# Layer norms from row sums and ScalarE squares, plain loads for broadcast rows, and two more products in halves, in an eight-core graph network

## What was changed

- The norms of layers 1 and 2 no longer use bn_stats and bn_aggr. The residual step before leaves each row's sum (accum_out), VectorE forms D·x − sum, ScalarE squares it with an accumulated sum, and GpSimd makes (sum · D + eps · D²)^-0.5. The ReLU moves to where the transposed rows are taken out of PSUM. Centring in layer 2 moves from ScalarE to VectorE. The ReLU of layer 0's result moves from attend_out to residual0.
- In layer 0, streams 1 to 3 compute the inverse deviation for both graphs in one step.
- a_rows, b_gcn and b_out are laid out 128 times in memory and loaded by a plain DMA, in place of partition_broadcast.
- support2 and support3 use halves for streams 0, 1 and 2, with two VectorE steps ahead of them and the weights cut by ScalarE and GpSimd.
- The head weights are loaded by ScalarE's queue as its first instruction.
- START has new times, so the order of steps on every engine is new.

```diff
-                sp.dma_start(a_sb[:], a_rows.partition_broadcast(P)).then_inc(s_a, 16)
+                sp.dma_start(a_sb[:], a_rows).then_inc(s_a, 16)
...
-                sp.dma_start(bg_sb[:, 0, :], b_gcn.partition_broadcast(P)).then_inc(s_b_gcn, 16)
+                sp.dma_start(bg_sb[:], b_gcn).then_inc(s_b_gcn, 16)
...
-                sp.dma_start(b3_sb[:, 0, :], b_out.partition_broadcast(P)).then_inc(s_b_out, 16)
+                sp.dma_start(b3_sb[:], b_out).then_inc(s_b_out, 16)
...
+            def scale0_pair(s):
+                pool.wait_ge(s_var[0], pair_of("variance0", s))
+                nc.gpsimd.tensor_tensor(rstd[s][:], meanvar[s][:, :, 1], eps[:], ALU.add).then_inc(s_veps_pair, 1)
+                pool.wait_ge(s_veps_pair, nth("scale0p", s))
+                nc.gpsimd.tensor_tensor(rstd[s][:], rstd[s][:], minus_half[:], ALU.pow).then_inc(s_rstd_pair, 1)
...
-                    pool.wait_ge(s_var[l], nth(f"variance{l}", q))
-                    nc.gpsimd.tensor_tensor(inv_std, meanvar[s][:, g, 1:2], eps[:, 0:1], ALU.add).then_inc(s_veps[l], 1)
+                    pool.wait_ge(s_square[l], nth(f"square{l}", q))
+                    nc.gpsimd.tensor_scalar(inv_std, squares[s][:, g:g + 1], float(D), EPS * D * D, ALU.mult,
+                                            ALU.add).then_inc(s_veps[l], 1)
...
         def _(act):
+            act.dma_start(Wp_sb[:], w_heads).then_inc(s_w_heads, 16)
...
-                                         ACT.Identity).then_inc(s_hT_hi[l], 1)
+                                         ACT.Relu).then_inc(s_hT_hi[l], 1)
...
-            def centre(l):
+            def square(l):
                 def step(q):
                     s, g = divmod(q, PAIR)
-                    act.wait_ge(s_negmean[l], nth(f"negmean{l}", q))
-                    nc.scalar.activation(xn[s][:, g, :], x_res[s][:, g, :], ACT.Relu,
-                                         bias=shift[s][:, g:g + 1]).then_inc(s_norm[l], 1)
+                    act.wait_ge(s_norm[l], nth(f"normalise{l}", q))
+                    nc.scalar.activation(squared[s][:, g, :], xn[s][:, g, :], ACT.Square, scale=1.0 / D,
+                                         accum_out=squares[s][:, g:g + 1]).then_inc(s_square[l], 1)
...
-                    dve.wait_ge(s_var[l], nth(f"variance{l}", q))
-                    nc.vector.tensor_scalar(xn[s][:, g, :], x_res[s][:, g, :], meanvar[s][:, g, 0:1], 0.0,
-                                            ALU.subtract, ALU.max).then_inc(s_norm[l], 1)
+                    done, step_before = ((s_res0, "residual0"), (s_res1, "residual1"))[l - 1]
+                    dve.wait_ge(done, nth(step_before, q))
+                    nc.vector.tensor_scalar(xn[s][:, g, :], x_res[s][:, g, :], float(D), sums[s][:, g:g + 1],
+                                            ALU.mult, ALU.subtract).then_inc(s_norm[l], 1)
...
-                nc.vector.tensor_tensor(x_res[s][:, g, :], bank[s][:, part(g, D)], x_in[s][:, g, :],
-                                        ALU.add).then_inc(s_res0, 1)
+                nc.vector.scalar_tensor_tensor(out=x_res[s][:, g, :], in0=bank[s][:, part(g, D)], scalar=0.0,
+                                               in1=x_in[s][:, g, :], op0=ALU.max, op1=ALU.add,
+                                               accum_out=sums[s][:, g:g + 1]).then_inc(s_res0, 1)
...
+            def conv_hi(l):
+                def step(s):
+                    dve.wait_ge(s_conv[l], nth(f"conv{l + 1}_out", s))
+                    nc.vector.tensor_copy(hT_r[s][0][:], hT[s][:]).then_inc(s_cut_hi[l], 1)
+                return step
+
+            def conv_lo(l):
+                def step(s):
+                    hi, lo = hT_r[s]
+                    dve.wait_ge(s_cut_hi[l], nth(f"conv{l + 1}_hi", s))
+                    nc.vector.tensor_tensor(lo[:], hT[s][:], hi[:].bitcast(f32), ALU.subtract).then_inc(s_cut_lo[l], 1)
+                return step
...
-                    pe.wait_ge(s_w_convs[l + 1], 16)
-                    pe.wait_ge(s_conv[l], nth(f"conv{l + 1}_out", s))
-                    for k in range(KC):
-                        last = mm(bank_of(q)[:, 0:D], hT[s][:, k, part(g, N)], Wc_sb[l + 1][:, k, :], k == 0, k == KC - 1)
+                    if s in (SUPPORT2_HALVES, SUPPORT3_HALVES)[l]:
+                        pe.wait_ge(s_w_lo[f"conv{l + 2}"], 1)
+                        pe.wait_ge(s_cut_lo[l], nth(f"conv{l + 1}_lo", s))
+                        last = by_nodes(bank_of(q)[:, 0:D], q, Wc_r[l + 1], hT_r[s])
+                    else:
+                        pe.wait_ge(s_w_convs[l + 1], 16)
+                        pe.wait_ge(s_conv[l], nth(f"conv{l + 1}_out", s))
+                        for k in range(KC):
+                            last = mm(bank_of(q)[:, 0:D], hT[s][:, k, part(g, N)], Wc_sb[l + 1][:, k, :], k == 0,
+                                      k == KC - 1)
```

More of the change, by code:

```diff
@@ L21 @@
[L21 to L45, removed]
@@ L70 @@
[L70 to L77, removed]
@@ L86 @@
[L86 to L98, removed]
+    heads_hi=(6.4,),
+    heads_lo=(9.11,),
+    gcn_hi=(13.9,),
+    gcn_lo=(18.59,),
+    att_cols=(21.6,),
+    att_hi=(30.61,),
+    att_lo=(32.91,),
+    conv1_w_hi=(28.21,),
+    conv1_w_lo=(35.5,),
+    conv2_w_hi=(23.14,),
+    conv2_w_lo=(39.07,),
+    conv3_w_hi=(28.99,),
+    conv3_w_lo=(52.35,),
@@ new lines @@
+    bias_less_one=(20.53,),
+    stats0=(3.15, 4.6, 6.49, 6.82, 7.71, 7.38, 11.81, 11.24),
+    variance0=(3.6, 5.05, 7.15, 7.27, 8.16, 8.04, 12.26, 11.7),
+    scale0=(3.82, 5.27),
+    normalise0=(5.16, 6.19, 8.81, 8.51, 9.72, 10.2, 13.81, 14.11),
+    scale0p=(None, 7.49, 8.44, 12.48),
+    transpose0g=(5.62, 6.65),
+    relu0g=(6.14, 7.16),
+    project0g=(6.96, 8.01),
+    project_out=(9.19, 14.42, 15.68, 23.66),
+    transform=(10.07, 16.36, 17.23, 24.88),
+    transform_out=(12.14, 17.43, 19.8, 25.95),
@@ new lines @@
+    to_nodes=(15.92, 19.14, 26.18, 29.12),
+    nodes_out=(16.87, 20.28, 27.37, 32.38),
+    scores=(12.9, 18.09, 22.2, 26.62),
+    mask_scores0=(14.59, 19.32, 23.44, 28.0),
+    tanh0=(17.91, 20.75, 24.96, 34.16),
+    mask_scores1=(15.73, 20.46, 24.58, 29.72),
+    tanh1=(18.85, 21.71, 26.42, 32.86),
+    attend=(21.11, 23.25, 28.02, 35.36),
+    attend_out=(22.66, 24.48, 29.51, 36.59),
+    back=(24.34, 25.74, 30.59, 40.89),
+    residual0=(26.11, 25.72, 26.5, 26.89, 33.25, 31.57, 41.52, 42.27),
@@ new lines @@
+    degrees=(16.87, 12.37, 13.48, 17.2),
+    lap_a=(29.12, 23.53, 22.58, 17.64),
+    adj_mask=(10.02, 12.7, 14.41, 18.13),
+    lap_b=(13.43, 21.18, 19.83, 21.88),
+    lap_c=(30.2, 24.61, 34.92, 31.55),
+    transpose0=(None, 9.28, 11.02, 15.48),
+    relu0=(None, 10.0, 11.66, 16.39),
+    relu0_lo=(None, 10.63, 12.88, 17.52),
+    project=(None, 11.46, 13.95, 19.67),
+    normalise1=(27.76, 27.52, 27.28, 29.48, 34.08, 32.29, 42.03, 43.72),
+    square1=(29.99, 31.13, 27.85, 31.76, 36.0, 33.8, 42.41, 45.94),
@@ new lines @@
+    scale1=(30.78, 32.13, 28.34, 34.15, 36.74, 37.52, 44.98, 46.44),
+    transpose1=(29.65, 31.25, 27.68, 31.03, 34.71, 34.49, 43.33, 44.93),
+    relu1=(30.35, 32.12, 28.73, 31.49, 35.47, 35.74, 44.14, 45.68),
+    relu1_lo=(30.86, 32.53, 29.14, 31.96, 36.01, 37.15, 44.55, 46.62),
+    gcn=(31.47, 33.34, 29.87, 32.62, 36.98, 37.92, 45.15, 48.41),
+    gcn_out=(32.87, 34.32, 31.19, 35.39, 37.92, 38.88, 46.23, 49.89),
+    laplacian=(34.06, 34.93, 32.19, 36.45, 38.64, 39.51, 47.14, 50.61),
+    residual1=(34.95, 36.34, 33.64, 37.48, 39.28, 40.14, 47.99, 51.28),
@@ new lines @@
+    normalise2=(35.77, 36.91, 34.7, 38.31, 39.84, 40.92, 48.77, 52.12),
+    square2=(38.39, 37.29, 35.11, 38.75, 40.24, 41.5, 49.49, 53.96),
+    scale2=(41.86, 38.29, 40.31, 42.63, 41.08, 44.2, 50.86, 55.73),
+    transpose2=(39.29, 37.7, 39.07, 40.67, 41.33, 42.38, 49.16, 52.74),
+    relu2=(39.71, 38.12, 39.98, 41.23, 41.86, 43.52, 49.85, 53.45),
+    relu2_lo=(40.59, 38.55, 41.16, 43.27, 42.94, 43.96, 50.56, 54.73),
+    wh=(41.65, 39.94, 42.6, 45.87, 43.66, 47.68, 51.04, 55.37),
+    wh_out=(42.77, 40.88, 43.78, 46.8, 44.65, 48.62, 52.17, 56.59),
@@ new lines @@
+    spread=(43.55, 41.55, 44.82, 47.57, 47.03, 49.47, 53.39, 57.11),
+    z_out=(44.4, 42.12, 46.3, 48.32, 48.07, 51.92, 53.71, 57.75),
+    logits=(44.89, 42.66, 47.28, 49.61, 50.27, 52.36, 54.12, 59.53),
+    exp=(45.3, 43.13, 47.68, 50.11, 50.77, 52.79, 54.59, 59.94),
+    reciprocal=(45.82, 43.66, 49.01, 50.89, 51.72, 53.63, 55.12, 60.47),
+    normalise_probs=(46.01, 43.84, 49.19, 51.64, 52.0, 53.82, 55.37, 61.5),
+    product=(46.6, 44.39, 49.65, 52.31, 52.96, 54.94, 56.1, 62.25),
+    elu_exp=(47.23, 45.03, 50.5, 53.18, 54.32, 56.95, 57.21, 62.89),
@@ new lines @@
+    elu_relu=(47.66, 45.45, 50.95, 53.69, 55.18, 57.45, 60.53, 63.32),
+    residual2=(48.44, 45.9, 51.78, 54.4, 57.12, 58.11, 60.98, 64.08),
+    stats3=(49.07, 46.95, 53.3, 55.51, 57.78, 58.57, 61.43, 65.58),
+    variance3=(49.52, 47.56, 54.02, 55.96, 59.11, 59.02, 63.65, 66.03),
```

(105 more changed lines are left out.)

71 lines of the change are left out of this document (8 added, 63 removed).

## The computation

```python
# x: (64, 128, 256) f32, adj: (64, 128, 128) of 0 and 1; D = 256
def norm_relu(x):                       # before each of the four layers
    m, v = mean(x, -1), var(x, -1)
    return maximum((x - m) / sqrt(v + 1e-5), 0)

h = norm_relu(x)                        # layer 0: 8 heads of 32
Xp = h @ Wp + bp                        # per head
attn = tanh(A * ((Xp @ C.T) @ Xp.T))
x = x + relu(attn @ Xp)
h = norm_relu(x)                        # layer 1
x = x + (D^-1/2 (A + I) D^-1/2) @ (h @ W + b)
h = norm_relu(x)                        # layer 2
Wh = h @ W
e = leaky_relu(Wh @ a[:256] + (Wh @ a[256:]).T, 0.2)
x = x + elu(softmax(where(A > 0.5, e, -9e15), axis=1) @ Wh)
h = norm_relu(x)                        # layer 3
h = relu(A @ (h @ W1) + b1)
h = relu(A @ (h @ W2) + b2)
x = x + A @ (h @ W3) + b3
```

## Baseline

| what | before |
|---|---|
| time, median of 3 runs | 100.57 us (100.49 to 101.97) |
| the profiled execution | 99.61 us, its span 97.8 us |
| spans of the cores | 94.9 to 97.8 us |
| busy over the span | PE 86.3, PEld 75.5, DVE 64.2, ACT 61.5, POOL 50.0 us |
| chain that ended last | PE 36%, DVE 24%, DMA 13%, SyncE issues 10% |
| granted TensorE clock | 1.00 in every stretch |
| DVE busy in 30:40, 40:50, 50:60 us | 9.88, 9.96, 9.65 us |
| ACT busy in 50:60, 60:70 us | 9.36, 9.14 us |
| PE busy in 60:70, 70:80, 80:90 us | 9.93, 10.00, 10.00 us |
| one centring pass on DVE (L608) | 343 ns |

### Profiler output for the unedited kernel

How to read it: one execution, slowest core, us unless ns; L and a number is a source line. 1 busy time by engine, 2 the same in 40 slices (tenths; PEclk the granted TensorE clock), 3 DMA queues, 4 the chain that set the end, 5 groups by cost and what they waited for, 6 DMA issues and landing times.

```text
span 97.8 us, 2193 instructions; the slowest of 8 cores (94.9 to 97.8 us)
## 1 busy us (share of the span) xinstructions
PE 86.3 (88%) x754; PEld 75.5 (77%) x754; DVE 64.2 (66%) x204; ACT 61.5 (63%) x151; POOL 50.0 (51%) x134
## 2 busy tenths in 40 slices
PE   5948699995179999999999979999999999999980
PEld 5927488873178885888999849797998999899860
DVE  0617799701999999999999998897492440101060
ACT  6014449780469899516659899998588738247410
POOL 3410980195299733979663579956547991000000
DMA  2879989999100000000000000000000030010114
GB/s 63 175 200 297 266 135 50 70 138 336 50 0 7 0 0 7 3 0 3 0 7 0 0 0 0 0 3 7 0 0 0 0 107 0 7 54 19 35 54 161
DMA packets 6154, 5.51 MB, mean 56 GB/s; under 512 B 640, under 2 KB 5376, under 8 KB 6144
## 3 DMA queue, kind: packets, MB, share of 16 engines
q1 hardware_dynamic: 6144, 5.38, 25.2%
HBM read 4.33 MB, written 1.05 MB: 55 GB/s over the span
## 4 chain that ended last, share of the span: by engine, by line
PE 36%; DVE 24%; DMA 13%; SPq 10%; POOL 5%; issue 4%; ACT 3%; DVEq 0%; POOLq 0%
PE score_ps L717 18%; PE bank L717 17%; DMA Wa_sb<-w_att 13%; DVE scores_sb L636 7%; DVE stats L583 3%; SPq L292 3%; SPq L298 2%; DVE hT_r_lo L622 2%; POOL rstd L373 2%; DVE x_res L646 2%; DVE u L655 1%; SPq L289 1%; DVE x_out L700 1%; DVE a_products L569 1%; DVE x_res L661 1%
## 5 line engine op out<-in xcount | busy, mean ns | idle before, releaser
L354 POOL TENSOR_TENSOR rstd<-rstd,minus_half 128x1 f32<-128x1 f32 x24 | 13.8, 577 | 1.9
L490 ACT ACTIVATE scores_sb<-scores_sb 128x1024 f32<-128x1024 f32 x8 | 8.5, 1058 | 2.8 <-DVE scores_sb L636 2.5
L352 POOL TENSOR_TENSOR rstd<-meanvar,eps 128x1 f32<-128x1 f32 x24 | 4.6, 191 | 10.6 <-DVE meanvar L590 10.6
L583 DVE BATCH_NORM_STATS2 stats<-x_res 128x6 f32<-128x256 f32 x24 | 9.7, 416 | 0.1
L636 DVE TENSOR_TENSOR scores_sb<-score_ps,adjT 128x1024 f32<-128x1024 f32 x8 | 9.5, 1210 | 0.0
L717 PE MATMUL bank<-W_sb,hT 128*128 128x256 f32 x32 | 8.1, 382 | 0.0
L717 PE MATMUL score_ps<-W_sb,hT 128*128 128x256 f32 x32 | 7.9, 379 | 0.0
L717 PE MATMUL bank<-hT_r_hi,Wp_r_hi 128*128 128x256 f32 x12 | 3.6, 300 | 3.4 <-DVE hT_r_lo L614 3.3
L717 PEld LDWEIGHTS score_ps<-W_sb,hT 128*128 128x128 f32 x32 | 5.9, 190 | 0.8
L717 PEld LDWEIGHTS bank<-W_sb,hT 128*128 128x128 f32 x32 | 5.8, 190 | 0.7
L700 DVE TENSOR_TENSOR x_out<-score_ps,x_res 128x256 f32<-128x256 f32 x4 | 1.7, 422 | 7.0 <-PE score_ps L717 7.0
(11 more groups left out here) (160 smaller groups left out, 295.0 us busy)
## 6 DMA issues: line engine op xcount, KB each, us to landing
out_x<-x_out SPq DMA_DIRECT2D x8, 128.0 KB, 1.8
x_in<-x SPq DMA_DIRECT2D x3, 256.0 KB, 5.7
W_sb<-w_conv SPq DMA_DIRECT2D x3, 256.0 KB, 12.6
adjT<-adj_t SPq DMA_DIRECT2D x4, 128.0 KB, 6.1
adj_in<-adj SPq DMA_DIRECT2D x4, 128.0 KB, 5.6
x_in<-x SPq DMA_DIRECT2D x2, 128.0 KB, 2.2
Wp_sb<-w_heads SPq DMA_DIRECT2D x1, 256.0 KB, 5.2
Wg_sb<-w_gcn SPq DMA_DIRECT2D x1, 256.0 KB, 5.5
```

The costliest lines, as they stand in the source:

```text
L352: nc.gpsimd.tensor_tensor(inv_std, meanvar[s][:, g, 1:2], eps[:, 0:1], ALU.add).then_inc(s_veps[l], 1)
L354: nc.gpsimd.tensor_tensor(inv_std, inv_std, minus_half[:, 0:1], ALU.pow).then_inc(s_rstd[l], 1)
L490: nc.scalar.activation(t, t, ACT.Tanh).then_inc(s_tanh[i], 1)
L583: nc.vector.bn_stats(stats[s][:, g, :], x_res[s][:, g, :]).then_inc(s_stats[l], 1)
```

## Expected

It took VectorE's early wait for attention weights, VectorE's work from 30 to 60 us, then TensorE as bounds. Terms of 4.5, 1.5, 1.7, 0.5 and minus 0.7 sum to 7.5 us off 100.57: 93.0 us, between 89.5 and 97.0.

## Timing with the edit

The kernel now needs 5.4% less time.

| | before | after |
|---|---|---|
| time, median | 100.54 us (100.49 to 101.97) | 95.70 us (94.65 to 95.81) |
| ratio after / before | | 0.946, 95% interval 0.936 to 0.957 |
| the profiled execution | 99.61 us, slowest core 97.8 us | 95.81 us, slowest core 94.0 us |
| spans of the cores | 94.9 to 97.8 us | 90.9 to 94.0 us |
| chain that ended last | PE 36%, DVE 24%, DMA 13%, SyncE issues 10% | PE 56%, DVE 18%, POOL 9%, DMA 8% |

The account below looks back on a forecast made before the run.

Parts of the forecast that it names:

- Plain loads: nearly all of the wait goes, 4.5 us: Near the start, plain loads bring the attention weights in several microseconds earlier, removing nearly all of VectorE's wait: 4.5 us.
- The wait of 4.97 us: VectorE standing idle near the start until the attention weights land at 24.02 us, while the broadcast rows load.
- VectorE loses a net 6.7 us of norm work, most of it comes back as waits: 1.5 us: On VectorE, 9.4 us of statistics leave and 8 centring passes arrive; of the net 6.7 us, 1.5 us counts.
- ScalarE gives up 8 passes and takes on 16 squares: minus 0.7 us: ScalarE, already 9.1 to 9.4 of 10 us busy, swaps 8 passes of 0.51 us for 16 similar squares: 0.7 us lost.
- The way to lose that the prediction named: Squares ahead of TensorE's work on ScalarE, later waits, delayed support2 and support3: 102 us; chance of slower 0.04.
- Halves: 1.7 us of 1.9: TensorE-bound tail: 0.71 us a graph against 0.87, 12 graphs and layers save 1.9 us, of which 1.7 is counted.
- Head weights one issue earlier: 0.5 us: In the loads, the head weights issued one place earlier save 0.5 us.

## Review

### Why the prediction was right in direction and range, and wrong in its reasons

The prediction was 93.0 us, 89.5 to 97.0; the kernel takes 95.70 us, 4.8 us less than before, where 7.5 us were forecast.

**The main cause of the measured outcome** is the new norms together with the order of steps made for them. With the loads, the f32 products and the place of the head weights put back as before, the kernel took 96.72 us against 100.63 before on the same chip, 3.9 us of the gain. Neither does it alone:

| ratio to before | old order | new order |
|---|---|---|
| old norms | 1 (with plain loads 0.973) | 1.041 |
| new norms | 0.992 (with plain loads) | 0.965 |

The mechanism shows in VectorE's time up to its last masking of layer 0's scores, mean over the cores, in us:

| kernel | busy before the first masking | busy from first to last | last masking starts | from there to the last sum |
|---|---|---|---|---|
| before | 7.7 | 18.3 | 35.2 | 59.0 |
| plain loads alone | 7.7 | 19.2 | 33.5 | 59.0 |
| new norms, old order, plain loads | 7.7 | 16.6 | 32.4 | 60.9 |
| new norms, new order | 10.0 | 14.4 | 31.9 | 59.0 |
| old norms, new order | 10.4 | 16.8 | 35.4 | 63.8 |

The norms save 2.6 us of work ahead of the last masking, net of what they add (19.2 to 16.6 us), and it comes 1.1 us earlier. The new order saves none there: it moves 2.2 us of other passes ahead of the first masking (7.7 to 10.0 us), which starts 2 us later, and the last one comes 0.5 us earlier, here with the slow loads. What the order is worth lies behind that point. In the old order the new norms lose 1.9 us there (59.0 to 60.9), in the new order nothing. Where it is lost shows on core 4 between 33 and 75 us: in the old order GpSimd waits 7.2 us for ScalarE's squares, in the new one 1.1 us. On the mean core norms and order together bring 3.3 us, all of it ahead of the last masking. The metric gains 3.9 us, since the cores also end closer together: at 93.0 to 94.1 us, before at 94.9 to 97.8.

In both kernels that change only norms or only order, the steps that the other half lacks were put into the order by hand, at one place each. So they show that the two don't add up, not that no old order could serve the new norms. The kernel with both also pairs the inverse deviations of layer 0, which these two do not. That can't carry much of the difference: in the new order without the pairing, and with old norms, the first masking starts 0.6 us later, while the time is 8.1 us longer. The remaining 0.9 us of the gain can't be given to one part: with plain loads and the head weights on ScalarE's queue, but without halves, the kernel took 95.57 us.

**Plain loads: nearly all of the wait goes, 4.5 us.** This is the step that failed. The wait of 4.97 us does go, but it was that of the slowest core. Over the eight cores the same wait took 0.6 to 5.0 us, 2.4 us on the mean; core 4 of the same execution had the shortest,

```profile
DVE a_products L569 <- DMA Wa_sb<-w_att: 0.6, 1, 0.6
```

Plain loads alone in the old kernel gave 3.1 us (97.55 against 100.63 us on that chip); on the mean core the last masking came 1.7 us earlier, since 0.8 us more work then fell between the maskings. In the changed kernel they give nothing that can be measured: with the broadcasts put back it took 95.38 us against 95.70, since its order has VectorE reach the attention columns only at 24.3 us on the slowest core, when the weights have landed; it waits for them on no core. The term was priced in the old order, while the diff also moved the waiting step behind two maskings.

**VectorE loses a net 6.7 us of norm work, most of it comes back as waits: 1.5 us.** This was too low and mis-framed. In the old order they cost about 1.9 us: the ratio rises from 0.973 (0.964 to 0.982) with plain loads alone to 0.992 (0.988 to 0.996), each against the kernel before on its own chip. With the new order, and the slow loads, they bring 3.9 us. The new START was in the diff and got no term. Also mis-sized: a centring pass takes 0.44 us, not 0.34.

**ScalarE gives up 8 passes and takes on 16 squares: minus 0.7 us.** A square with its read takes 0.63 us (426 and 206 ns), not 0.51, and ScalarE's busy time rose from 61.5 to 65.5 us. No run has the price of this alone. The way to lose that the prediction named, squares that stand in front of work others wait for, is what the old order shows: GpSimd waits for them and 1.9 us are lost. The new order avoids it.

**Halves: 1.7 us of 1.9.** The matmuls cost what was forecast, 0.12 us from start to start. Without the halves the part behind the last masking takes 59.1 us against 58.2, so they give 0.9 us there; one place at which the other half is lost is a weight remainder of 1.28 us on GpSimd that stands on the chain near 58.5 us in front of a softmax step. That this accounts for all of the loss was not tested. At the end even the 0.9 us is not seen: the kernel without halves has its last masking 1.1 us earlier, part of it by luck with the clock, and the medians, 95.57 and 95.70 us, do not tell the two apart.

**Head weights one issue earlier: 0.5 us.** As ScalarE's first instruction their load shares the DMA engines with the first rows of x: the first statistics start at 4.3 us on the mean core, and at 3.0 with the head weights back on SyncE's queue. The first masking then starts at 16.6 us against 16.0. In time, 94.48 us on a chip on which the kernel before took 99.97 (0.948) and 95.70 us (0.946) do not tell the two apart, so there is no gain of 0.5 us to be seen. The Trainium skill says in "DMA: Bandwidth & Descriptors", section "Issuing engines are not separate DMA queues", that DMAs from different engines interleave on the same 16 DMA engines and that issuing from several saves only the sequencer's time; the delay of the first statistics, from 3.0 to 4.3 us, agrees with it.

**TensorE's clock** is a loss that the prediction did not have. On core 0 of after, the rows of x for the second stream come late, TensorE has nothing to do from 9 to 11.7 us, and the granted clock then falls to 0.50. Windows of core 0, then of core 5 (busy us and count of PE, PEld, DVE, ACT, POOL; clock; DMA share and GB/s):

```profile
9.00:12.00 3.00, 0.34 (x3) 0.35 (x4) 2.77 (x11) 0.84 (x2) 1.81 (x4) 1.00 0.83 209
12.00:17.00 5.00, 5.00 (x35) 4.44 (x37) 4.93 (x16) 2.49 (x5) 1.60 (x3) 0.66 0.92 216
```

```profile
9.00:12.00 3.00, 2.57 (x18) 2.02 (x17) 2.97 (x9) 1.43 (x3) 0.77 (x1) 1.00 0.92 254
12.00:17.00 5.00, 5.00 (x65) 4.74 (x65) 4.97 (x12) 3.26 (x8) 1.58 (x3) 1.00 0.98 316
```

From 12 to 17 us core 0 has 35 matmul records and core 5 has 65; core 0 ends at 94.0 us, core 5 at 90.9 us. A mean clock of 0.66 over 5 us is 1.7 us of full clock lost; if all of it reached the end, an estimate, that core would have ended near 92.3 us. Four of the eight cores of after had a mean clock of 0.980 to 0.982 in this execution; in the other three it was three, two and one. It is not the change's own loss: the kernel before has such cores too, one in its profiled execution and none to five in others. With the head weights back on SyncE's queue all eight cores were at 0.995 or more in the profiled execution, but so were they at 0.994 or more with the head weights on ScalarE's queue and no halves. So the loss comes and goes between executions; whether the early load of the head weights makes it more frequent was not tested, and no run took it away by itself. What it adds to the 2.7 us by which the forecast was missed stays open.

### What to carry to other kernels

A wait in the trace is worth what the new order makes of it. When a change also moves the waiting step, look at where that step will stand, and read the wait on all cores, not only on the one that the page shows. In a kernel with a fixed order on each engine, shorter work and the order that uses it are one change: price and test them as a pair, and each of them alone, because either alone can be a loss.

### What the runs showed of the hardware

- On the slowest core of before, while the broadcast rows were loaded to 128 partitions, the DMA engines were 80% or more busy in each slice and moved 50 to 138 GB/s; with the laid-out copies the slowest core of after moved 199 GB/s or more from the fourth to the eighth slice. The attention weights behind them landed 8.3 to 12.6 us after their issue on the eight cores of before, and 5.5 to 7.5 us on those of after. Broadcasts are not slow every time: with them put back into the changed kernel, four of its cores had the weights after 6.8 to 7.4 us.
- At the lower level of the clock (1.2 GHz), a halves matmul of 256 columns starts every 0.21 us, at the upper (2.4 GHz) every 0.12 us; core 0 of after shows the first from 14.5 to 15.8 us:

```profile
14.18 0.56 PE L755 MATMUL bank<-hT_r_hi,Wp_r_hi 128*128 128x256 f32 x1
14.54 0.41 PE L755 MATMUL bank<-hT_r_lo,Wp_r_hi 128*128 128x256 f32 x1
14.76 0.41 PE L755 MATMUL bank<-hT_r_hi,Wp_r_lo 128*128 128x256 f32 x1
```

  The granted clock was 0.50 from 14.5 to 15.8 us and 1.00 from 16 us on. The Trainium skill gives, in "TensorE: Matmul & The Clock Gate", section "Wait — 56ns, not 53.3ns?", start-to-start times of N / 1.2 GHz and N / 2.4 GHz plus about 2.5 ns, an estimate of 213 and 109 ns for these 256 columns; the trace agrees with the first within its reading and shows a little more, 0.12 us, for the second.
- A pass that also leaves a row sum is followed by a read of that sum: 0.21 us on ScalarE behind a square of 0.43 us, 0.08 us on VectorE behind a residual step of 0.42 us.
